# One more middle field of chunk 1 looked up in the summed tables, and new orders on every engine

**Profile.** How to read it: one execution, slowest core, us unless ns; L and a number is a source line. 1 busy time by engine, 2 the same in 40 slices (tenths; PEclk the granted TensorE clock), 3 DMA queues, 4 the chain that set the end, 5 groups by cost and what they waited for, 6 DMA issues and landing times.

```text
span 187.3 us, 4351 instructions
## 1 busy us (share of the span) xinstructions
PE 165.3 (88%) x1644; PEld 110.7 (59%) x1659; DVE 143.4 (77%) x384; ACT 80.2 (43%) x145; POOL 119.0 (64%) x124
## 2 busy tenths in 40 slices
PE   0897566986699999999779999999999999999993
PEld 0363335443455675566646566777776767778881
DVE  0436759994999899999967699999779998963230
ACT  3479595788028503535101342334161324471313
POOL 5878787778778777877878777777877872000000
PEclk9999998899699999999999999999999999999999
DMA  6999999999988999979988998668511110000000
GB/s 198 420 371 398 384 388 390 393 390 375 342 228 310 403 394 387 376 252 314 278 243 239 395 382 277 138 117 201 214 25 28 28 28 20 2 3 0 0 0 0
DMA packets 13269, 43.70 MB, mean 233 GB/s; under 512 B 3056, under 2 KB 3968, under 8 KB 13120
## 3 DMA queue, kind: packets, MB, share of 16 engines
q1 hardware_dynamic: 9392, 39.42, 59.4%
q0 software_dynamic: 3712, 3.81, 8.0%
q10 hardware_dynamic: 144, 0.19, 0.3%
HBM read 43.14 MB, written 0.27 MB: 232 GB/s over the span
## 4 chain that ended last, share of the span: by engine, by line
PE 54%; POOL 15%; DVE 13%; DMA 9%; issue 7%; ACT 1%; DVEq 0%; ACTq 0%
POOL rows L430 15%; PE ph L1220 12%; PE ph L1224 10%; PE ph L1221 10%; DMA rows<-tab,front 4%; DVE mid_sums L507 3%; DMA stage<-middle 3%; PE ph L1240 3%; PE ph L1244 3%; PE ph L1241 3%; PE s L1169 2%; DVE picked L565 2%; DMA front<-front_rows 2%; PE g L1199 2%; DVE z L618 2%
## 5 line engine op out<-in xcount | busy, mean ns | idle before, releaser
L430 POOL DMA_INDIRECT rows<-tab,front x68 | 69.6, 1024 | 22.1 <-issue 20.1
L440 POOL DMA_INDIRECT rows<-tab,front x48 | 46.8, 976 | 14.6 <-issue 14.6
L1220 PE MATMUL ph<-z_hi,w_hi 126*128 126x512 f32 (+1 forms) x96 | 43.8, 456 | 2.8 <-DVE mid_rest L482 2.6
L1224 PE MATMUL ph<-z_lo,w_hi 126*128 126x512 f32 (+1 forms) x96 | 38.2, 398 | 1.2 <-issue 1.2
L1221 PE MATMUL ph<-z_hi,w_lo 126*128 126x512 f32 (+1 forms) x96 | 38.2, 397 | 0.0
L1220 PEld LDWEIGHTS ph<-z_hi,w_hi 126*128 126x128 f32 (+1 forms) x96 | 18.5, 193 | 10.4 <-issue 4.6
L538 DVE TENSOR_SCALAR hots<-hots,front 125x2048 bf16<-125x2048 bf16 x28 | 20.8, 754 | 2.8 <-ACT hots L878 2.7
L1224 PEld LDWEIGHTS ph<-z_lo,w_hi 126*128 126x128 f32 (+1 forms) x96 | 18.3, 191 | 6.0 <-issue 1.7
L929 ACT CAST z_hi<-z 126x512 fp32r<-126x512 f32 (+1 forms) x24 | 14.9, 620 | 15.5 <-DVE z L618 15.2
L1221 PEld LDWEIGHTS ph<-z_hi,w_lo 126*128 126x128 f32 (+1 forms) x96 | 18.5, 193 | 2.6
L618 DVE TENSOR_TENSOR z<-factors,g 126x512 f32<-126x512 f32 (+1 forms) x18 | 12.2, 682 | 6.2 <-PE g L1199 3.6
(11 more groups left out here) (121 smaller groups left out, 247.4 us busy)
## 6 DMA issues: line engine op xcount, KB each, us to landing
stage<-middle SPq DMA_DIRECT2D x17, 800.0 KB
hots<-shelf_scratch SPq DMA_DIRECT2D x17, 512.0 KB, 7.9
stage<-early SPq DMA_DIRECT2D x3, 768.0 KB
stage<-middle SPq DMA_DIRECT2D x3, 750.0 KB
stage<-early SPq DMA_DIRECT2D x3, 640.0 KB
rows<-tab,front POOLq DMA_INDIRECT x116, 3.5
slot_b<-slot_scratch SPq DMA_DIRECT2D x8, 224.0 KB, 6.4
stage<-early SPq DMA_DIRECT2D x3, 512.0 KB
```

The costliest lines, as they stand in the source:

```text
L430: pool.indirect_dma_start(rows[:, slot, i, :], None, gathered[i], bass.IndirectOffsetOnAxis(ap=idc[:, n, i:i + 1], axis=0)).then_inc(rows_ ...
L440: pool.indirect_dma_start(rows[:, slot, i, :], None, gathered[i], bass.IndirectOffsetOnAxis(ap=idc[:, n, i:i + 1], axis=0)).then_inc(rows_ ...
L1220: pe.matmul(ph[m][:, :], hi, z_hi[0:n, zi, :], start=(k == 0), stop=False)
L1224: mm = pe.matmul(ph[m][:, :], hi, z_lo[0:n, zi, :], start=False, stop=(k == KCH - 1))
```

**Timings so far.**

| | before |
|---|---|
| median of 3 runs | 188.98 us (188.57 to 189.47) |
| profiled execution, its time | 189.13 us |
| its span | 187.3 us |
| PE busy | 165.3 us (88%) |
| DVE busy | 143.4 us (77%) |
| ACT busy | 80.2 us (43%) |
| POOL busy | 119.0 us (64%), 116 gathers |
| granted clock of TensorE, mean | 0.982 |
| PE busy in 0 to 20, 20 to 40, 40 to 60 us | 12.59, 14.71, 16.80 us |
| PE busy in 60 to 80, 80 to 100 us | 19.82, 17.48 us |
| PE busy in 100 to 170 us, by tens | 9.83, 10.00, 10.00, 9.93, 10.00, 10.00, 9.94 us |
| POOL busy in 150 to 160, 160 to 170 us | 4.72, 0.00 us |
| one 512-column spread matmul (line 1105) | 422 ns |
| one one-hot comparison of `mid_pick` (line 575) | 312 ns |

**Task.**

```python
e = jnp.stack([tbl_f[ids[:, f]] for f in range(39)], axis=1)     # 2048 x 39 x 64
s = jnp.sum(e, axis=-1)                                          # 2048 x 39
z = s[:, ROW] * s[:, COL]                                        # all 741 pairs of fields
h = jnp.concatenate([z, dense_ctx], axis=1)                      # 757 columns
h = jnp.maximum(h @ W_top1 + b_top1, 0.0)                        # 757 x 512
h = jnp.maximum(h @ W_top2 + b_top2, 0.0)                        # 512 x 256
return h @ W_top3
```

**Patch.** Chunk 1 looks up five middle fields in place of four. Four gathers of POOL (one for each tile) go, and one spread, one copy, twelve 100-column matmuls and four `mid_pick` comparisons come. `mid_hot(1)` compares five rows of 512 in place of four, and each `mid_look` of chunk 1 now needs the parts of the fifth middle table. The spread takes its row from `mid_row`. The steps of the SyncE, DVE, ACT and PE lists stand in another order nearly everywhere; POOL's list keeps its form.

```diff
-SUMMED = (1, 4, 5, 5)
+SUMMED = (1, 5, 5, 5)
...
         def spread(c, f, bank):
-                row = c * LANE + f
+                row = c * LANE + f if f < NE else mid_row(c, f - NE)
```

SyncE (loads; the part with moves that matter for the middle tables):

```diff
             load_shelves(1, 5)
+            load_shelves(1, 6)
             load_middle(2, 2)
             load_middle(2, 3)
             load_middle(3, 0)
             load_middle(3, 1)
-            load_shelves(1, 6)
             load_middle(3, 2)
             load_middle(3, 3)
-            load_shelves(2, 0)
             load_middle(4, 0)
             load_middle(4, 1)
             load_middle(4, 2)
             load_middle(4, 3)
-            load_slots(2)
+            load_shelves(2, 0)
             load_shelves(2, 1)
```

DVE, around the first product matmuls:

```diff
+            hot(1, 0)
             sum_a(0, 2)
-            split_w1(5)
-            multiply(0, 0, S0)
-            multiply(0, 1, G1)
-            multiply(0, 2, S1)
+            multiply(0, 0, G1)
+            multiply(0, 1, G0)
+            pick(1, 0, S0)
             z_low(0, 0)
             z_low(0, 1)
-            hot(1, 0)
-            sum_a(0, 3)
             split_mid(0, X3)
             row_sum(1, 0, 0)
...
+            mid_pick(0, 3, 0, 1, G1, 4)
+            sum_a(0, 3)
+            split_a(0)
```

PE, around the fifth middle table (its L1 and L2 steps at the turn from chunk 0 to chunk 1):

```diff
             L1(0, 5, 2)
+            L1(0, 5, 3)
+            pe.wait_ge(shelf_copied, 50)
+            mid_sum(4, 0, S1)
...
             L2(0, 1, 0)
+            mid_sum(4, 1, S1)
             L2(0, 1, 1)
...
+            sel(1, 1, G1)
+            mid_sum(4, 2, S1)
             L2(0, 2, 0)
...
             L2(0, 2, 1)
...
+            mid_sum(4, 3, S1)
+            L2(0, 3, 0)
             pe.wait_ge(z_ready, 7)
-            sel(1, 2, G1)
-            mid_sum(4, 1, G0)
-            L2(0, 3, 0)
+            sel(1, 2, S0)
+            L1(1, 0, 0)
+            pe.wait_ge(mid_calc, 10)
+            mid_look(1, 0, 0, 5, G0)
...
             L2(0, 3, 1)
-            L1(1, 0, 0)
-            pe.wait_ge(z_ready, 8)
-            mid_look(1, 0, 0, 4, S1)
-            pe.wait_ge(z_ready, 9)
-            mid_look(1, 1, 0, 4, G1)
-            mid_sum(4, 2, G0)
-            mid_sum(4, 3, G0)
```

More of the change, by code:

```diff
@@ L633, in _ @@
             ids()
+            hot(0, 0)
             mid_ids()
-            hot(0, 0)
-            split_dense()
             hot(0, 1)
+            split_tables(0)
+            slot_copy(0, 4, G0)
             hot(0, 2)
-            split_tables(0)
-            sum_a(0, 0)
[L641 to L646, removed]
+            split_w1(0)
+            slot_copy(0, 5, S0)
@@ L647, in _ @@
+            pick(0, 0, G0)
+            hot(0, 3)
+            split_w1(1)
+            pick(0, 1, G1)
+            split_w1(2)
+            pick(0, 2, S1)
+            split_w1(3)
+            split_w1(4)
+            split_tables(1)
+            sum_a(0, 0)
             slot_copy(0, 6, S0)
             hot(0, 4)
+            split_w1(5)
+            hot(0, 5)
+            pick(0, 3, S0)
+            hot(0, 6)
             sum_a(0, 1)
-            split_tables(1)
-            pick(0, 2, X3)
-            pick(0, 3, S1)
@@ L653, in _ @@
[L653 to L657, removed]
             split_tables(2)
[L659 to L662, removed]
             mid_hot(0)
+            pick(0, 4, X3)
+            pick(0, 5, S1)
+            pick(0, 6, G0)
             split_w2()
+            split_dense()
+            hot(1, 0)
             sum_a(0, 2)
-            split_w1(5)
-            multiply(0, 0, S0)
@@ L681, in _ @@
-            z_low(0, 2)
[L682 to L687, removed]
-            sum_b(0, 1)
[L689 to L693, removed]
+            multiply(0, 2, G0)
+            mid_pick(0, 1, 0, 1, S0, 2)
+            dve.wait_ge(mid_picked_ready, 1)
@@ new lines, in _ @@
+            mid_pick(0, 2, 0, 1, S1, 3)
+            hot(1, 1)
+            row_sum(1, 1, 0)
+            dve.wait_ge(mid_picked_ready, 2)
+            mid_pick(0, 3, 0, 1, G1, 4)
+            sum_a(0, 3)
+            split_a(0)
+            row_sum(1, 1, 1)
+            hot(1, 2)
+            pick(1, 1, G0)
+            row_sum(1, 2, 0)
+            sum_b(0, 0)
+            row_sum(1, 2, 1)
+            z_low(0, 2)
+            multiply(0, 3, S0)
+            row_sum(1, 3, 0)
+            sum_b(0, 1)
@@ L694, in _ @@
+            pick(1, 2, S1)
+            hot(1, 3)
             row_sum(1, 3, 1)
-            multiply(0, 3, S1)
-            hot(1, 2)
+            multiply(0, 4, S1)
+            split_rows(1)
             sum_b(0, 2)
-            multiply(0, 4, G1)
+            z_low(0, 3)
+            hot(1, 4)
+            hot(1, 5)
+            z_low(0, 4)
             sum_b(0, 3)
-            z_low(0, 3)
+            hot(1, 6)
+            pick(1, 3, G1)
             split_b(0)
-            split_rows(1)
@@ L703, in _ @@
[L703 to L710, removed]
+            pick(1, 4, S0)
+            pick(1, 5, G1)
             row_sum(3, 0, 0)
+            pick(1, 6, S0)
+            row_sum(3, 0, 1)
+            multiply(0, 5, S0)
+            row_sum(3, 1, 0)
             z_low(0, 5)
-            pick(1, 3, S1)
-            pick(1, 4, S0)
-            hot(1, 6)
@@ L716, in _ @@
[L716 to L721, removed]
             row_sum(3, 1, 1)
             row_sum(3, 2, 0)
-            h1_low(0, 2)
[L725 to L730, removed]
+            h1_low(0, 0)
+            row_sum(3, 2, 1)
+            h1_low(0, 1)
@@ L731, in _ @@
+            row_sum(3, 3, 0)
+            row_sum(3, 3, 1)
+            split_mid(2, G0)
+            multiply(1, 0, S0)
+            mid_hot(1)
+            h1_low(0, 2)
             z_low(1, 0)
             split_rows(3)
-            mid_hot(1)
-            multiply(1, 2, G1)
+            multiply(1, 1, G1)
+            h1_low(0, 3)
+            split_mid(4, S1)
             sum_a(1, 0)
+            sum_a(1, 1)
+            sum_a(1, 2)
             dve.wait_ge(mid_picked_ready, 3)
-            mid_pick(1, 0, 0, 4, S1, 5)
+            mid_pick(1, 0, 0, 5, G0, 5)
@@ L738, in _ @@
+            dve.wait_ge(mid_picked_ready, 4)
+            mid_pick(1, 1, 0, 5, S1, 6)
+            multiply(1, 2, S0)
+            dve.wait_ge(mid_picked_ready, 9)
+            mid_pick(1, 2, 0, 5, G1, 7)
             z_low(1, 1)
             sum_b(1, 0)
[L740 to L746, removed]
@@ L747, in _ @@
-            mid_pick(1, 3, 0, 4, S1, 8)
+            sum_a(1, 3)
+            dve.wait_ge(mid_picked_ready, 14)
+            mid_pick(1, 3, 0, 5, G0, 8)
+            sum_b(1, 1)
+            split_a(1)
+            z_low(1, 2)
+            sum_b(1, 2)
+            sum_b(1, 3)
             hot(2, 0)
-            sum_a(1, 3)
-            split_a(1)
+            split_b(1)
+            multiply(1, 3, G0)
+            multiply(1, 4, S0)
             hot(2, 1)
-            z_low(1, 2)
-            sum_b(1, 1)
@@ L754, in _ @@
[L754 to L759, removed]
             z_low(1, 3)
             hot(2, 2)
+            multiply(1, 5, G0)
+            z_low(1, 4)
+            mid_hot(2)
             hot(2, 3)
[L763 to L766, removed]
             hot(2, 4)
+            hot(2, 5)
+            pick(2, 0, G1)
@@ L768, in _ @@
             z_low(1, 5)
+            pick(2, 1, S0)
             pick(2, 2, G0)
-            hot(2, 5)
+            hot(2, 6)
             pick(2, 3, G1)
-            hot(2, 6)
-            mid_hot(2)
+            h1_low(1, 0)
+            h1_low(1, 1)
             pick(2, 4, G0)
             pick(2, 5, S0)
[L776 to L780, removed]
+            pick(2, 6, G1)
@@ L781, in _ @@
+            h1_low(1, 2)
             sum_a(2, 0)
-            dve.wait_ge(mid_picked_ready, 20)
+            dve.wait_ge(mid_picked_ready, 19)
+            mid_pick(2, 0, 0, 5, S1, 9)
+            dve.wait_ge(mid_picked_ready, 24)
             mid_pick(2, 1, 0, 5, G0, 10)
-            h1_low(1, 2)
+            sum_a(2, 1)
+            sum_a(2, 2)
             h1_low(1, 3)
+            multiply(2, 0, G1)
+            multiply(2, 1, S0)
             hot(3, 0)
-            sum_a(2, 1)
-            multiply(2, 0, G1)
+            z_low(2, 0)
@@ L789, in _ @@
+            dve.wait_ge(mid_picked_ready, 29)
+            mid_pick(2, 2, 0, 5, S1, 11)
+            dve.wait_ge(mid_picked_ready, 34)
+            mid_pick(2, 3, 0, 5, G0, 12)
+            z_low(2, 1)
+            multiply(2, 2, S0)
+            sum_a(2, 3)
+            split_a(2)
+            pick(3, 0, S1)
             sum_b(2, 0)
-            multiply(2, 1, G0)
             sum_b(2, 1)
[L792 to L802, removed]
             z_low(2, 2)
             sum_b(2, 2)
+            hot(3, 1)
+            hot(3, 2)
+            multiply(2, 3, S0)
             sum_b(2, 3)
+            multiply(2, 4, G1)
+            z_low(2, 3)
             mid_hot(3)
+            z_low(2, 4)
             split_b(2)
-            multiply(2, 3, G1)
@@ L809, in _ @@
[L809 to L815, removed]
+            pick(3, 1, G0)
+            hot(3, 3)
+            pick(3, 2, S0)
```

(365 more changed lines are left out.)

428 lines of the change are left out of this document (150 added, 278 removed).

**Predicted.** From about 48 us on PE was taken to bound the kernel; 0.9 us of added work less 2.0 us of wait gave -1.1 us, so 187.9 us, 8 times in 10 between 185.2 and 190.6.

**After the run.** New time over old: 1.0353, so slower.

| | before | after |
|---|---|---|
| median of 4 runs each | 188.77 us (187.87 to 189.47) | 195.19 us (193.76 to 197.5) |
| ratio, 95% interval | | 1.0353 (1.0291 to 1.0415) |
| profiled execution, its time | 189.13 us | 193.76 us |
| its span | 187.3 us | 192.0 us |
| PE busy | 165.3 us | 166.1 us |

The kernel became 3.5% slower. They are taken within one series of runs, and differ by up to 0.6% from the quotient of the medians beside them. The two profiled executions differ by 4.7 us of span: 3.9 us of it is idle time of PE, 0.8 us busy time.

The account below looks back on a forecast made before the run.

Parts of the forecast that it names:

- fifth middle table: PE's wait for its last piece, 1.0 us before; now needed by chunk 1's lookups, the wait expected to stay about as long.
- 0.9 us of work on PE: On PE's path: twelve 100-column matmuls, at most 0.7 us, and one spread of 0.4 us; about +0.9 us in sum.
- first product matmuls: PE waits 2.6 us for split_mid(0) ahead of them; with sum_a(0, 3) behind the split, 2 us should go.
- slow side: Fifth table's pieces land no sooner, PE stands some 3 us more: 190.5 us; slower by over 0.5% given 0.23.
- PE's idle time after 48 us: PE's idle time from about 48 us on, put at about 3 us, in calling the kernel bound by PE.
- its relief: Four gathers fewer, 5.6 us of POOL, all after chunk 0's gathers; counted as nothing on the path.

**Why the prediction was wrong.**

**The main cause.** The change moved one load of SyncE to a late place: that of chunk 2's slots, with which DVE picks the looked-up values. In the changed list it stands behind the store of chunk 0 and four broadcasts of 512 KB, and not ahead of the stretch in which SyncE is held. It left from 101.35 us on in place of 86.8 us, and the pick that needs it started at 115.44 us. DVE stood 3.52 us for it, PE 3.36 us. After that wait PE ran at a lower clock until about 120.2 us: six product matmuls started about 0.43 us apart in place of 0.23 us, and fifteen lookup matmuls took 1.25 us of the chain of waits where fifteen took 0.69 us at the full clock. Together that is 3.36 + 6 x 0.20 + 0.56 = 5.1 us; the profiled executions differ by 4.7 us in all. With the slot load alone put ahead of the store the kernel took 188.86 us, 1.0099 of before in place of 1.0353. With the slot load alone put late in the kernel before, the time was 1.0346 of before.

**The step that failed.** The prediction added 0.9 us of work on PE, took off 2.0 us for one wait that the new order would end, and came to 187.9 us. It summed the order's effects from two places only, the first product matmuls and the fifth middle table, and put every other move of the four lists at nothing, without a reason. One of those moves cost most of what was lost: with the slot load alone put back ahead of the store, 1.0353 of before fell to 1.0099. The diff of the loads that it rested on showed `load_slots(2)` leaving its old place; it did not follow where the step went, or what stood ahead of it there. Its slow side, 190.5 us, named the fifth table, and the range ended at 190.6 us. The order was the right place to look, since PE is bound by fixed work there; but in a stretch where PE is busy for 10.00 of 10 us, a late transfer opens a hole, and a new order can lose as well as win. The prediction also read PE's idle time after 48 us as about 3 us; the trace of the kernel before has 3.4 us from 48 to 170 us and 3.1 us behind that, 6.5 us in all. Its sum does not use this figure.

**The fifth middle table.** The prediction expected a wait for it about as long as before, 1.0 us. In the kernel after, PE waited 0.24 us for its first piece, at 81.82 us, and for no other; its last piece was summed from 89.66 us on in place of 92.39 us, and PE was busy for 19.76 of 20 us from 80 to 100 us. So the wait was shorter than forecast, and the table was no trouble. The longer waits for middle tables below are for the first (2.1 us) and the third (1.7 us).

**The first product matmuls.** The prediction let 2 us of the 2.6 us wait go. The wait did go, but the first product matmul of chunk 0 started at 47.37 us in place of 48.31 us, only 0.9 us sooner. PE had stood elsewhere on the way: 4.3 us for one pick of chunk 0, as the waits of PE show (engine, tile and line, what it waited for; us in total, times, longest).

```profile
PE g L1106 <- DVE picked L565: 4.3, 1, 4.3
PE g L1145 <- DVE picked L565: 3.4, 1, 3.4
PE ph L1124 <- DMA stage<-middle: 2.1, 3, 1.1
PE g L1124 <- DMA stage<-middle: 1.7, 2, 1.0
PE s L1124 <- DMA stage<-middle: 0.2, 1, 0.2
```

The chain of waits of the kernel after tells how that first wait came about: ACT's rounding of the first weights stands ahead of a copy of slots and waits for the weights until 20.77 us, and DVE's first weight split waits behind it, ahead of its own slot copy and the pick.

```profile
11.69 9.07 DMA rows<-w
20.77 0.02 issue
20.79 0.63 ACT w_hi L888
...
22.05 0.68 DVE slot_b L551
22.73 0.67 DVE picked L565
23.40 0.05 issue
23.44 0.61 PE g L1106
```

Over the first 60 us PE stood 16.5 us after and 15.9 us before (60 us less the busy times of the three stretches of 20 us). What the new order took from one wait it gave to others. The cause of the 4.3 us wait was read off the trace and not tried by itself.

**The added work.** The prediction put it at 0.9 us on PE. With the slot load early, PE was busy for 164.8 us with five lookups and for 164.1 us with four, 0.7 us more, near the forecast. What it adds to the time stays open. The ratios, 1.0099 with five and 1.0015 with four, differ by 1.6 us, but come from different series and chips, and the medians themselves, 188.86 and 188.68 us, by 0.2 us. With the slot load late the pair goes the other way, 1.0353 with five and 1.0424 with four, with overlapping intervals. So neither sign nor size of it is shown, and whether the 1% that is left with the slot load early is the fifth lookup is open.

**POOL.** That its relief is worth nothing on the path held: POOL was busy for 3.9 us less, and the kernel was slower; with the slot load early and the four gathers put back, the time was 1.0015 of before, so they cost nothing that can be told.

**The rival inside the queue.** The slots could be late because the store ahead of them holds the queue, or because of the broadcasts ahead of them. Neither alone is it. With the store of chunk 0 alone moved behind the loads, the time stayed at 1.0305 of before, as the next load waits for the lookups of chunk 1 anyway. With the slot load alone moved directly behind that store, ahead of the broadcasts, it was 1.0313: the slots came in time, but DVE waited 2.26 us for a broadcast, while the DMA engines were busy throughout (a share of 1.01 from 104 to 112.5 us). What helped was to send these 4 x 224 KB before the queue is held until 97 us. In the changed kernel the DMA engines had room there (a share of 0.55 from 85 to 97 us); with the slot load moved into that stretch the share was 0.78.

**What to carry to other kernels.**

When a diff reorders the steps of a queue, list every transfer that changed places, and for each the wait that stands ahead of it and the bytes that leave before it. A load whose data are free to be fetched belongs ahead of the next step that blocks its queue: here it opened no wait there, and behind it, it competed with everything that was held up. On an engine that is busy without a gap, the price of a late transfer is the wait and, behind the longer waits of these runs, a stretch at the slower clock.

**What the runs showed of the hardware.**

The wait of 3.36 us cost PE half as much again in clock (6 x 0.20 + 0.56 = 1.8 us). Busy time of the kernel after in three stretches (the stretch, its length, busy us and instructions of PE, weight loads, DVE, ACT and POOL, then the granted clock of PE, the share of the DMA engines, GB/s) shows the level before, in and behind the hole:

```profile
104.00:112.50 8.50, 8.11 (x46) 5.61 (x46) 7.34 (x11) 2.75 (x6) 6.37 (x8) 1.00 1.06 332
112.50:116.20 3.70, 0.38 (x8) 0.00 (x0) 0.76 (x2) 0.00 (x0) 2.79 (x4) 1.00 0.97 284
116.20:120.20 4.00, 3.96 (x25) 3.25 (x26) 3.48 (x6) 0.60 (x1) 3.09 (x4) 0.57 0.36 108
```

The granted clock was 1.00 up to the hole and within it, and 0.57 in the four microseconds behind it, near the lower of the two levels (1.2 in place of 2.4 GHz). PE had been idle for 3.36 us, after 30 us in which no wait was over 0.20 us. The product matmuls of 512 columns started 0.43 us apart there and 0.23 us apart later. By the Trainium skill (TensorE: Matmul & The Clock Gate, section "Wait — 56ns, not 53.3ns?") back-to-back matmuls of 512 columns start 426.7 ns apart at the low clock and 215.7 ns at the full one; by that rule, the trace agrees at the low clock, and its 0.23 us at the full clock is a little over. In the kernel before the same had stood at the first product matmuls, behind a wait of 2.65 us: starts 0.43 us apart until 51.4 us, at a granted clock of 0.50. From 60 us on that kernel's clock was 1.00 in every stretch.

The other runs show both sides. With the slot load late in the kernel before, PE waited 6.17 us, and the granted clock was 0.50 from 112.5 to 116.2 us. With four lookups and the slot load late it waited 4.98 us, and with the store moved behind the loads 2.8 us; the clock was 0.50 from 116.2 to 120.2 us in both. With the slot load directly behind the store PE had two shorter waits, of 1.19 us ahead of 110.23 us and of 1.11 us ahead of 114.44 us, and the clock stayed at 1.00 from 104 to 120.2 us.
